# New prelude, router quarters in bodies 0 to 2, sort spread to body 7, eight sends a body, 71 expert tiles in loops of 16

## The edit

- **Prelude.** The weights come in two halves (M's, N's) ahead of x's columns, of which only quarter 0 comes there; `gate`, `rmsw` and `zbias` are loaded by ACT's queue. `p2` is filled by POOL and not by DVE, and POOL makes the gate parts of batch 0 (`gate_parts(0)`) and not DVE. M and N are made in four pieces between T0, DL0, Z0 and Z1, their high and low halves by ACT and DVE likewise; `router(0)` comes after T1. `scores(0)` of unit 0 and U0 to U3 of batch 0 come ahead of the first arguments.
- **Router.** Quarters 1, 2 and 3 come in bodies 0, 1 and 2, between `r_gt` and the second arguments, and are turned behind the second scores. A quarter writes `acc`, so it waits for DVE's sum of the body before, and the weighs wait for its logits' copy. SP loads columns 2 and 3 behind `value_rows(1)` and the last x tiles behind its body 1.
- **Statistics of rows.** Tiles 4 to 15 are done in two groups (4 and 8 tiles) at other places of body 0.
- **Sort.** Its pieces are smaller and begin in body 2; `ranks` stands in body 4; the slots are known at the end of body 6.
- **Sends.** 8 tiles a body in bodies 7 to 14.
- **Experts.** 71 tiles (64 + 8 - 1); loops of 16 tiles, 3 of them, with static tiles ahead and behind; SP's loop stays at 4. `statistics(15)` runs at the start of the experts, and `project(0)` waits for its first step. Ahead of the last `project`, PE makes the first half of `scores(16)` and U0; ACT copies U1 of body 16 ahead of `out_rstd(15)`. Body 16 and 17 of ACT stand outside its loop.

```diff
 XW = D + 4
 C_RMS = D
-ST = NT + E
+ST = NT + E - 1
+RT = NT + E
 CONSTS = 17
 FIRST, STEP, EARLY = 16, 4, 4
 STATS = (NT - FIRST) // STEP
 READY = 8
-SENDS, SENT0 = 6, 4
+SENDS, SENT0, ZEROS = 8, 7, 4
+TURNED = 5
 SEND_END = SENT0 - (-NT // SENDS)
-X_TILES = ((0, EARLY), (EARLY, FIRST), (FIRST, 28), (28, NT))
+X_TILES = ((0, EARLY), (EARLY, READY), (READY, 28), (28, NT))
 NS = 4
+TILES = 16


...
-        def later(stage):
+        def later(stage, first=2):

             def run(k, q):
-                if not (isinstance(k, int) and k < 2):
+                if not (isinstance(k, int) and k < first):
                     stage(k, q)
             return run

         def staggered(stages, eng):

             low, high = -3, ST + 1
-            start, end = NS, (ST - NS) // NS * NS
+            start, end = NS, NS + (ST - 2 * NS) // TILES * TILES

...
-            with eng.Fori(start // NS, end // NS) as i:
-                for q in range(NS):
-                    step(NS * i + q, q, False)
+            with eng.Fori(0, (end - start) // TILES) as i:
+                for q in range(TILES):
+                    step(TILES * i + (start + q), (start + q) % NS, False)
             for k in range(end, high):
...
                 names = " ".join("abcd"[:len(t.shape) - 1])
                 return t[:] if len(t.shape) == 2 else t[:].rearrange(f"p {names} -> p ({names})")

             tiles(0)
-            for dst, name in ((ident[:], "c_ident"), (gate[:, 0:E], "gate"), (rmsw[:], "rmsw")):
-                sp.dma_start(dst, a[name]).then_inc(gate_in, 16)
-            for dst, name in ((wlog, "wlog"), (zbias, "zbias")):
-                sp.dma_start(dst[:], a[name]).then_inc(wlog_in, 16)
+            sp.dma_start(ident[:], a["c_ident"]).then_inc(gate_in, 16)
+            sp.dma_start(wlog[:], a["wlog"]).then_inc(wlog_in, 16)
+            for k in range(2):
+                sp.dma_start(wstage[:, 2 * k:2 * k + 2], a["w4"][2 * k:2 * k + 2].rearrange("k p d -> p k d")).then_inc(wstage_in[k], 16)
             columns(0)
-            sp.dma_start(wstage[:], a["w4"].rearrange("k p d -> p k d")).then_inc(wstage_in, 16)
...
                 write(1)
                 sp.wait_ge(gpart_step, NGS * c + NGS)
                 sp.dma_start(g_dram.rearrange("p h t -> h p t"), pg[GP:ZR]).then_inc(gsent, 16)
-                if not (isinstance(c, int) and c == 0):
+                if isinstance(c, int) and c == 0:
+                    columns(1, 0, 1024)
+                else:
                     sp.wait_ge(arg_full, 3 * c)
                 read(0)
                 read(1)
...
             value_rows(0)
-            sp.wait_ge(mn_full, 4)
             tiles(1)
-            columns(2)
-            columns(3)
+            columns(1, 1024, 1024)
             tiles(2)
-            for dst, name in ((kP, "c_kP"), (tileid, "c_tile"), (lng, "lng"), (lnb, "lnb")):
-                sp.dma_start(flat(dst), a[name]).then_inc(w_in, 16)
-            for dst, name in ((before, "c_before"), (allones, "c_all"), (eid, "c_eid")):
-                sp.dma_start(flat(dst), a[name].bitcast(BF16)).then_inc(w_in, 16)
+            for dst, name in ((lng, "lng"), (lnb, "lnb")):
+                sp.dma_start(flat(dst), a[name]).then_inc(lng_in, 16)
...
-                elif isinstance(b, int) and b < SENT0:
+                elif isinstance(b, int) and b < ZEROS:
                     zero_rows(b)
                 store(b - 1, i - (1 - k), 1 - k, stored_half)
                 load_base(b + 1, 1 - k, loaded_half)

             value_rows(1)
-            tiles(3)
+            sp.wait_ge(mn_full, 4)
+            columns(2)
+            columns(3)
+            for dst, name in ((kP, "c_kP"), (tileid, "c_tile")):
+                sp.dma_start(flat(dst), a[name]).then_inc(w_in, 16)
+            for dst, name in ((before, "c_before"), (allones, "c_all"), (eid, "c_eid")):
+                sp.dma_start(flat(dst), a[name].bitcast(BF16)).then_inc(w_in, 16)
             sp.wait_ge(zero_set, 1)
             zero_rows(0)
             body(1, 0, 1, False, False)
+            tiles(3)
             body(2, 1, 0, False, False)
...
                     if n == 0 and not first:
                         pe.wait_ge(ln_step, 4 * b - 3)
-                    if n == 0 and first:
-                        pe.wait_ge(logit_out, 4)
+                    if n == 0 and isinstance(b, int) and b < 3:
+                        pe.wait_ge(logit_out, b + 2)
                     pe.wait_ge(mult_done, 6 * b + (2 * n + 2))

...
                 arguments(b, k, 0, first)
-                scores(b, k, 0, first, (0,))
-                r_u(b, k, (0,))
-                scores(b, k, 0, first, (1,))
-                r_u(b, k, (1,))
+                if rest:
+                    scores(b, k, 0, first, (0,))
+                    r_u(b, k, (0,))
+                if not first:
+                    scores(b, k, 0, first, (1,))
+                    r_u(b, k, (1,))
                 if seam:
                     pe.wait_ge(yx_done, ST)
                 if one:
                     r_gt(b, c)
-                if first:
-                    router(2)
+                if isinstance(b, int) and b < 3:
+                    if not first:
+                        pe.wait_ge(ln_step, 4 * b - 3)
+                    router(b + 1)
                 arguments(b, k, 1, first)
-                r_u(b, k, (2, 3))
-                if first:
-                    turn_logits(2)
+                if not first:
+                    r_u(b, k, (2, 3))
                 scores(b, k, 1, first, (0,))
                 scores(b, k, 1, first, (1,))
+                if isinstance(b, int) and b < 3:
+                    turn_logits(b + 1)
                 arguments(b, k, 2, first)
-                if first:
-                    router(3)
-                else:
-                    weigh(b, 0, first, first_heads)
+                weigh(b, 0, first, first_heads)
                 scores(b, k, 2, first)
-                if first:
-                    turn_logits(3)
                 if two:
                     r_turn(b, "T", b + 2)
-                if first:
-                    weigh(b, 0, first, first_heads)
                 if one:
                     r_z(b, kn, (0, 1))
...
                 def project(k, q):
+                    if isinstance(k, int) and k == 0:
+                        pe.wait_ge(ln_step, 4 * HALF - 3)
+                    if isinstance(k, int) and k == ST - 1:
+                        pe.wait_ge(xT_done, ST)
+                        scores(HALF, 0, 0, False, (0,))
+                        r_u(HALF, 0, (0,))
                     if not (isinstance(k, int) and k < 2):
...
                 pe.wait_ge(h_done, ST)

             pe.wait_ge(gate_in, 48)
             gate_mean()
-            router(0)
             r_turn(None, "T0", 0)
+            mn_products(0)
             r_logits(None, "DL0", 0, "T0")
-            turn_logits(0)
-            mn_products()
-            router(1)
+            mn_products(1)
+            mn_products(2)
             pe.wait_ge(mn_used, 1)
             r_z(None, 0, (0, 1))
+            mn_products(3)
+            pe.wait_ge(gate_ready, 1)
             r_turn(None, "T1", 1)
+            router(0)
             pe.wait_ge(mn_used, 2)
             r_z(None, 0, (2, 3))
             r_gt(None, 0)
-            turn_logits(1)
             r_logits(None, "DL1", 1, "T1")
+            turn_logits(0)
+            pe.wait_ge(mn_used, 4)
+            scores(0, 0, 0, True, (0,))
+            r_u(0, 0, (0,))
+            scores(0, 0, 0, True, (1,))
+            r_u(0, 0, (1, 2, 3))
             pe.wait_ge(level_in, 32)
-            pe.wait_ge(mn_used, 4)
             body(0, 0, first=True)
-            for b in range(1, 4):
+            for b in range(1, TURNED + 1):
                 body(b, b % 2)
-            with pe.Fori(2, HALF // 2) as i:
+            with pe.Fori((TURNED + 1) // 2, HALF // 2) as i:
                 body(2 * i, 0)
                 body(2 * i + 1, 1)
             experts()
...
                     loglam(c)
+                if isinstance(b, int) and b == HALF:
+                    u_out(b, 1)
                 if not first:
                     out_rstd(b - 1)
-                u_out(b, 1)
+                if not first and not (isinstance(b, int) and b == HALF):
+                    u_out(b, 1)
+                if isinstance(b, int) and b < 3:
+                    logitsT_out(b + 1)
                 if first:
-                    deviations(1, EARLY, FIRST - EARLY)
-                    logitsT_out(2)
+                    deviations(1, EARLY, READY - EARLY)
                 exps(b, k, 1, first)
+                if isinstance(b, int) and b < 3:
+                    logits_out(b + 1)
                 if one:
                     value_high(c)
                 if first:
-                    rms(0, 0, EARLY)
-                    rms(1, EARLY, FIRST - EARLY)
+                    act.wait_ge(rstd_done, 2)
```

(73 more changed lines are left out.)

195 lines of the change are left out of this document (103 added, 92 removed).

## The program it belongs to

```python
q, k, v = (x @ Wq.T), (x @ Wk.T), (x @ Wv.T)      # 8 heads of 128
g = -softplus(x @ Wg.T + bg);  G = cumsum(g)      # gate of each head, along time
lam = softplus(x @ Wdl.T + Lparam)                # a factor for each dyadic level of t - s
A = (q k^T / sqrt(128)) * exp(G_t - G_s) * lam[level(t, s)]    # for s <= t
attention = layernorm((A v) @ Wo.T + x) * ln_g + ln_b
xr = x * rsqrt(mean(x*x) + 1e-6) * rms_w
e = argmax(xr @ gate_w.T);  top = max(softmax(xr @ gate_w.T))
mixture = top * (silu(xr @ W1[e] + b1[e]) @ W2[e] + b2[e])     # 8 experts, 512 hidden
```

## The kernel as it stood

| | us |
|---|---|
| median of 3 runs | 772.12 |
| lowest and highest run | 771.39, 772.32 |
| profiled execution, its own time | 770.07 |
| its span, first to last instruction | 768.2 |
| PE busy (share of the span) | 735.6 (96%) |
| DVE, ACT, POOL busy | 559.6, 547.3, 498.3 |
| mean granted TensorE clock | 0.991 |

### Profiler output for the unedited kernel

One profiled execution on the slowest core, in us unless ns is written; L12 is line 12 of the kernel. 1 busy time (PEld: TensorE's weight loads), 2 busy tenths in 40 slices (PEclk: granted clock), 3 DMA queues, 4 the chain that ended last, 5 costly groups with the idle time before them and its releaser, 6 DMA issues.

```text
span 768.2 us, 23902 instructions
## 1 busy us (share of the span) xinstructions
PE 735.6 (96%) x6940; PEld 671.0 (87%) x6940; DVE 559.6 (73%) x1315; ACT 547.3 (71%) x1643; POOL 498.3 (65%) x906
## 2 busy tenths in 40 slices
PE   5798999999999999999999999999999999999996
PEld 3577889999899899899999998899989999999995
DVE  5668998888888778755455444677877777777866
ACT  4677788888888887755555556577777777777664
POOL 1223448777877877447777775377777777777685
PEclk9999999999999999999999999899999999999999
DMA  6776445433434433332222221233333333333342
GB/s 254 242 200 171 125 116 151 117 111 110 113 113 123 122 95 85 81 86 67 70 66 66 69 66 31 69 90 91 90 92 92 102 100 96 97 98 93 89 109 63
DMA packets 105451, 81.12 MB, mean 106 GB/s; under 512 B 10056, under 2 KB 95549, under 8 KB 104899
## 3 DMA queue, kind: packets, MB, share of 16 engines
q1 hardware_dynamic: 101315, 72.11, 34.4%
q0 software_dynamic: 4096, 8.53, 4.1%
HBM read 45.74 MB, written 34.86 MB: 105 GB/s over the span
## 4 chain that ended last, share of the span: by engine, by line
PE 84%; DVE 8%; DMA 3%; issue 2%; ACT 2%; SPq 0%; DVEq 0%; ACTq 0%
PE acc L727 20%; PE arg L792 9%; PE misc L593 8%; PE misc L595 7%; PE misc L594 7%; PE arg L699 6%; PE sc L593 5%; PE sc L595 5%; PE sc L594 5%; PE acc L802 4%; PE misc L802 4%; DVE att L1179 1%; DMA val<-gates_by_part 1%; PE sc L784 1%; DMA values_by_level<-p 1%
## 5 line engine op out<-in xcount | busy, mean ns | idle before, releaser
L948 ACT ACTIVATE expo<-arg,negG 128x128 f32<-128x128 f32 x768 | 208.3, 383 | 52.0 <-PE arg L699 50.3
L727 PE MATMUL acc<-u,att 128*128 128x128 f32 x1536 | 190.2, 277 | 0.1
L727 PEld LDWEIGHTS acc<-u,att 128*128 128x128 f32 x1536 | 179.9, 192 | 0.6 <-ACT logit L899 0.4
L1179 DVE TENSOR_TENSOR att<-sc,expo 128x512 f32<-128x512 f32 x192 | 123.3, 683 | 15.5 <-ACT expo L948 8.3
L1017 ACT ACTIVATE att<-arg,b1t 128x128 f32<-128x128 f32 x288 | 82.0, 368 | 61.3 <-PE arg L792 61.3
L858 ACT CAST z_p<-misc 128x512 fp32r<-128x512 f32 x128 | 75.0, 586 | 51.3 <-PE misc L595 43.7
L1132 DVE TENSOR_TENSOR z_p<-misc,z_p 128x512 fp32r<-128x512 f32 x128 | 85.2, 684 | 17.9 <-ACT z_p L858 17.5
L1455 POOL TENSOR_TENSOR idle<-idle 1x1 f32<-1x1 f32 x194 | 38.9, 200 | 88.4 <-ACT rstd L866 39.9
L593 PE MATMUL sc<-z_p,xT_p 128*128 128x512 f32 x192 | 81.5, 424 | 0.1
L792 PE MATMUL arg<-att,w1cur 128*128 128x128 f32 x576 | 77.3, 277 | 1.1
L593 PE MATMUL misc<-xT_p,m_p 128*128 128x256 f32 x256 | 77.0, 301 | 0.6 <-DVE z_p L1132 0.6
(11 more groups left out here) (170 smaller groups left out, 1664.0 us busy)
## 6 DMA issues: line engine op xcount, KB each, us to landing
values_by_level<-p SPq DMA_DIRECT2D x64, 217.7 KB
val<-values_by_level SPq DMA_DIRECT2D x64, 217.7 KB
rows_by_slot<-rowst SPq DMA_DIRECT2D x4, 1188.0 KB, 7.3
xs<-rows_by_slot SPq DMA_DIRECT2D x72, 66.0 KB, 1.8
y_by_slot<-got SPq DMA_DIRECT2D x72, 64.0 KB, 1.5
out<-base SPq DMA_DIRECT2D x32, 128.0 KB, 1.9
w<-in_xT SPq DMA_DIRECT2D x2, 1024.0 KB, 8.4
wstage<-in_w SPq DMA_DIRECT2D x1, 2048.0 KB, 9.6
```

The lines of the kernel that those rows point to most:

```text
L727: mm = nc.tensor.matmul(acc[:, qt, :], att[:, n, h, :], u[:, ks, h * D:(h + 1) * D], start=(h == 0 and n < 2), stop=(h == H - 1 and n != 1))
L948: ins = nc.scalar.activation(expo[:, m, h, :].rearrange("p (a c) -> p a c", a=2), arg[:, :, h, :], ACT.Exp, bias=negG[:, k, ks, h:h + 1])
L1179: nc.vector.tensor_tensor(att[:, n, 4 * half:4 * half + 4, :], sc[:, half], expo[:, m, 4 * half:4 * half + 4, :], ALU.mult).then_inc(mult_ ...
```

## Timing with the edit

New time over old: 0.994, so faster.

| | before | after |
|---|---|---|
| median, us | 772.22 (6 runs) | 767.54 (6 runs) |
| lowest and highest run | 771.39, 775.02 | 765.73, 770.03 |
| profiled execution, its own time | 770.07 | 770.03 |
| its span | 768.2 | 768.1 |
| mean granted TensorE clock | 0.991 | 0.988 |

The ratio is 0.994, 95% interval 0.992 to 0.996: 4.7 us faster. The forecast was 765.0. The unchanged code of after, run again beside three variants, gave 766.82 (764.32 to 767.8), ratio 0.992 (0.990 to 0.9945). The two profiled executions hardly differ in length, although the medians do: the one of after is the slowest of its six, the one of before lies 2 us under its median. So both profiles of after are read here, and "again" is the second one (own time 766.85, span 764.9), which lies at its kernel's median.

What follows compares the result with a forecast made beforehand. PE, busy 735.6 of 768.2 us, bounds the steady part. Terms -6.5, +3.3, +7.7, -5.6 and -6.0 sum to -7.1 from 770.07: 763.0, plus 2.05 for the median: 765.0; range 760 to 770, 8 in 10 from 756 to 770.5.

Steps and rivals of the forecast that it cites:

- the term that matters: Bodies 7 to 14: two more sends make POOL's turn 20.3 to 20.5 us against PE's 17.89; plus 7.7 us.
- Sends, +7.7: Eight sends a body: late finish holds SP's store, base load and value rows; plus 7.7 us, bounds 0 and plus 10.
- near 20.3 us: Sign: bodies 9 to 14 this long, a wait for value rows at their head, no wait in POOL.
- POOL keeps up: First rival, sends: the 7.7 us is not paid, perhaps because the store does not hold SP; 757.3 us, chance 0.25.
- Experts and seam, -11.6: Expert loop and the seam after it: minus 5.6 us for tile and wraps, minus 6.0 for the seam.
- the experts' -5.6: Expert loop: one tile less minus 1.9, fewer wraps minus 4.0, statistics(15) plus 0.3; bounds minus 6 and minus 2.
- The wrap's price: Expert loop: each wrap costs 0.31 us; 16 wraps become 3, minus 4.0 us.
- the argument against stalls: Expert loop: two-body loops, some 150 matmuls a body against 16 tiles of 9, are longer on PE and wrap without loss.
- Sort, +3.3: Later sort: more DVE pieces ahead of the turn in bodies 5, 6 and 7; plus 3.3 us, bounds plus 1 and plus 5.
- Bodies 1 to 3, +0.9: Router quarters, late ACT and 1.0 us for tiles(3): 61.7 us for 60.85, plus 0.9.
- my own mark of 4 us: Sign of being wrong: bodies 1 to 3 grow by more than 4 us.
- Prelude and body 0, -7.4: Start to body 1's first arguments: 53.26 becomes 45.9 us, with body 0's first arguments at about 26.0; minus 7.4.

Runs made afterwards that it cites:

- Six sends: The changed kernel, but only six of the eight rows tiles of each of bodies 7 to 14 are sent: 762.38 us.
- a turn of 18.8 us: The changed kernel, but ACT does the first two of the five gate split steps for bodies 7 to 16, POOL the last three: 766.14 us.
- finish ahead of the sends: The changed kernel, but in bodies 7 to 14 POOL's finish(b-1) stands ahead of the eight sends, not behind them: 773.47 us.

## Afterwards

### Why the prediction was right, and where it was not

The time, 767.54 for 765.0, lies in the range and on the forecast's side, and what the forecast called the term that matters is there: POOL's turn is longer than PE's. Its path to PE was only in part the forecast's. By the profiles the change is -3.2 us (again) where the sum said -7.1. The time came nearer than that because of the 2.05 us by which the median stood above the profiled execution of before, and which the forecast added: again has its profiled execution at its median. So 3.9 us of misses became 1.8 in the median. That is luck. Point by point:

- **Sends, +7.7.** +4.9 in after and +6.3 in again. The turn was foreseen at 20.3 to 20.5 and is 20.1. The forecast put all of the price on value rows that the store holds back. For these it was too high, for two reasons: the store to base load took 2.3 us (271.59 - 269.33), not the 3.56 of the earlier trace rows, and from the write to the arguments it is 9.3 us (282.03 - 272.72), not 10.75. The first was no accident of the one body read: bodies 9 to 15 of the kernel before have 2.9 to 3.9. In bodies 9 to 12 there the store was issued within 0.9 us behind the reads of an expert's weights, in after 5 to 10 us behind them; that this made it land sooner was not tested. Head waits behind a held store come to 2.2 us in after (1.40 and 0.75) and 1.8 in again (1.08 and 0.69). The rest came by a path that the forecast did not name: POOL's late operations beside DVE's, 3.0 us of waits for DVE in again, 0.8 in after. Bodies 9 to 14 were to be near 20.3 us; only bodies 12 and 13 came to 19.0 to 20.1. Six sends took the loss away, and a turn of 18.8 us a part of it; that POOL keeps up is refuted.
- **Experts and seam, -11.6.** -12.3 in again, -8.7 in after with its late rows; the seam is 11.8 us as worked out, and both were confirmed alone. Against before, the experts' -5.6 is -5.76 alone. The wrap's price in it is that of the kernel before; put back into the changed kernel, wraps cost 0.2 each. The difference between the two loop forms was not looked into. In the argument against stalls a tile is 17 matmuls on PE (8 of hidden, 8 of project and the turn) and not 9, and a body 178: some 270 for some 350 in a turn of the loops, so the two-body loop is the longer one all the same.
- **Sort, +3.3.** +3.3 in again (0.45, 0.8, 1.45, 0.6 for bodies 4 to 7), +4.2 in after, where the head of body 8 waits 0.85 us. The sum is right; by bodies it was to be 0, 0.8, 1.6 and 1.0.
- **Bodies 1 to 3, +0.9.** +4.7: this is the step that failed, and by my own mark of 4 us. I had the load of 2.3 MB ahead of value_rows(3), and priced it at 1.0. In pieces behind the value rows it freed 4.5 us in body 2 and 2.1 in body 3. The value write took 4.72 us in SP's queue (1.82 in the earlier trace rows), the head waited 4.3, and the low clock behind the wait cost as much as half the wait again. Body 1, at 20.8, was 1.3 better than forecast: ACT's first exponentials came 3.5 us behind the arguments (51.80 - 48.26) and not 4.5.
- **Prelude and body 0, -7.4.** -5.2. Body 0 is 20.0 us as I had it (19.9); the first arguments came at 28.2 and not 26.0. In the twelve profiles of kernels with this prelude they came at 26.6 to 28.8 and body 1's at 47.8 to 51.0, never at the forecast's 45.9. SP issued the gates' read at 21.40 and they landed 6.8 us later, where the kernel before needed 3.8 (22.96 to 26.80): the DMA engines were busy for 93% of that time, and for 53% in the kernel before (windows in after and in before):

```profile
20.00:28.23 8.23, 5.93 (x30) 4.26 (x30) 3.27 (x6) 3.02 (x8) 0.00 (x0) 1.00 0.93 219
```
```profile
20.00:26.80 6.80, 4.78 (x39) 4.13 (x36) 4.65 (x10) 3.85 (x8) 0.00 (x0) 1.00 0.53 138
```

  I had named the half of columns(1) queued ahead, and given it no time of its own.
- **Not foreseen:** a wait of up to 3.2 us for rows at the experts' start, in some executions.

Both misses look like one: transfers that stand ahead of a small urgent one in SP's queue. For bodies 1 to 3 the runs show it; for the prelude no run moved the columns, and it is argued from the window above. The Trainium skill (DMA: Bandwidth & Descriptors, Queues, rings and completion order) has each DMA engine take its descriptors of one queue in ring order; bodies 1 to 3 fit that, by the wait that moved with the load and left when it stood behind. The bounds for bodies 1 to 3 came from a row where that load stood elsewhere.

### What to carry to other kernels

Price a large load by what is issued behind it within its transfer time, and add the low clock that a wait of some microseconds brings; cut it into pieces and put each behind the urgent transfer, not ahead. When one engine's turn is longer than the bound's, sum the lag over the bodies, take off the slack of the chain that hangs on it, and ask also beside which operations of a third engine the late work now falls; shorten the turn with an engine that has idle time at that very point, and leave its order alone unless you know whom it was keeping quiet. A loop's length and one padded tile can be worth as much as a rebuilt prelude.

### What the runs showed of the hardware

- After a head wait of 4.3 us, the granted clock was 0.88 over the next body, a mean of its two levels (1.2 and 2.4 GHz); the body took 20.3 us, and 18.2 with the same work at 1.00.
- Some of DVE's operations on 128x4 elements took 0.53 to 1.05 us and not 0.17 to 0.22 while POOL ran tensor operations or copies beside them; the same ones beside POOL's sends did not (finish ahead of the sends, again and six sends).
- Indirect sends on POOL are mostly 1.26 us apart with eight in a row as with six; the first of a row stood up to 1.8 us from the second.
